# Row sums of a weight matrix: from two broadcast products to one transposing product and transfers through DRAM

## The diff under test

The eight row sums go into columns 16 to 23 of `bias`. One product with the identity transposes all 24 columns (bias and sums) into rows. ScalarE copies the rows, VectorE makes the low part, and transfers take it on: the rows go to DRAM as 1024 sums and are read back into all partitions (`w_sum`), and the high and low rows of the sums go to the rows 64, 65 and 96 of `b_lo`. `w_nat` has six buffers in place of three. The gate sums use a free part of `z_ps[2]`, and their product and that of the bias stand right ahead of the aggregation products.

```diff
@@ -43,12 +43,13 @@
 NG = CH // OG
 REP = P // K
 AGG_BANK = 2
-GS = 160
+GS = 256
 WB = 366
 HK = 4
 TS = 256
 ROW_HI, ROW_LO = 64, 96
-NAT = 3
+NAT = 6
+ROWS = TILES + KC
 
 
 G = 3
@@ -125,13 +126,11 @@
         w_lo = sb("w_lo", [P, KC * NCOL], F32R)
         nat_at = place()
         w_nat = sb("w_nat", [P, NAT, D])
-        w_sum = over("w_sum", [P, D], nat_at + 8192)
+        w_sum = over("w_sum", [P, D], nat_at + 4 * 3 * D)
         t_hi = {1: sb("t1_hi", [P, HK * WB], F32R), 2: sb("t2_hi", [P, HK * WB], F32R),
                 4: over("t4_hi", [P, HK * WB], nat_at, F32R)}
         t_lo = {1: sb("t1_lo", [P, HK * WB], F32R), 2: sb("t2_lo", [P, HK * WB], F32R),
                 4: over("t4_lo", [P, HK * WB], nat_at + 4 * HK * WB, F32R)}
-        r_col = sb("r_col", [P, KC])
-        r_diag = sb("r_diag", [P, KC, P])
         g_part = sb("g_part", [P, GZ])
         w_gate = sb("w_gate", [P, GZ])
         par_at = place()
@@ -180,9 +179,11 @@
         lora_t = sb("lora_t", [P, 2, P], F32R)
         lora_b = sb("lora_b", [P, 2, P], F32R)
         split2 = sb("split2", [P, 2, 2, ER], F32R)
-        bias_t_hi = sb("bias_t_hi", [TILES, P], F32R)
-        bias_t_lo = sb("bias_t_lo", [TILES, P], F32R)
-
+        bias_t_hi = sb("bias_t_hi", [ROWS, P], F32R)
+        bias_t_lo = sb("bias_t_lo", [ROWS, P], F32R)
+        bias_t_32 = sb("bias_t_32", [ROWS, P])
+
+        r_dram = nc.dram_tensor("row_sums", (KC, P), F32, kind="Internal").ap()
         z_ps = [ps(f"z_ps{g}") for g in range(G)]
         o_ps = [ps(f"o_ps{g}") for g in range(G)]
         t_ps = ps("t_ps")
@@ -250,13 +250,12 @@
         bb_lo = sem("bb_lo")
         last_hi = sem("last_hi")
         last_lo = sem("last_lo")
-        row_hi_ready = sem("row_hi_ready")
-        row_lo_ready = sem("row_lo_ready")
         wn_loaded = [sem(f"wn_loaded{n}") for n in range(NAT)]
         r_step = sem("r_step")
-        diag_step = sem("diag_step")
-        sum_mm = sem("sum_mm")
-        sum_ready = sem("sum_ready")
+        rows_copied = sem("rows_copied")
+        sums_spread = sem("sums_spread")
+        sums_out = sem("sums_out")
+        sums_shared = sem("sums_shared")
         b_hi_ready = sem("b_hi_ready")
         b_lo_ready = sem("b_lo_ready")
         x_hi_ready = sem("x_hi_ready")
@@ -381,8 +380,24 @@
                 load_xn(t + 1, 1 - parity)
                 load_rows(t + 1)
 
+            def spread_sums():
+
+                sp.wait_ge(main_done, 2 * G)
+                r_hi, r_lo = bias_t_hi[TILES:ROWS, :].bitcast(F32), bias_t_lo[TILES:ROWS, :].bitcast(F32)
+                for row, src in ((ROW_HI, r_hi), (ROW_HI + 1, r_hi), (ROW_LO, r_lo)):
+                    sp.dma_start(b_lo[row:row + 1, :].bitcast(F32), src).then_inc(sums_spread, 16)
+
+            def share_sums():
+
+                sp.wait_ge(sums_out, 16)
+                sp.dma_start(w_sum[:, :], r_dram.rearrange("n c -> (n c)").partition_broadcast(P)).then_inc(sums_shared, 16)
+
             sp.wait_ge(bias_t_lo_ready, 1)
+            sp.wait_ge(rows_copied, 1)
+            sp.dma_start(r_dram, bias_t_32[TILES:ROWS, :]).then_inc(sums_out, 16)
+            spread_sums()
             step(0, 1, keep=True)
+            share_sums()
             step(1, 0, keep=True)
             sp.wait_ge(x_lo_ready, 1)
             load_xt(4, 0)
@@ -447,17 +462,9 @@
             pool.wait_ge(consts, 9)
             nc.gpsimd.tensor_copy(expert_no[:, :], expert_i[:, :]).then_inc(expert_ready, 1)
 
-            def diagonal(n):
-                pool.wait_ge(r_step, n + 1)
-                nc.gpsimd.tensor_scalar(r_diag[:, n, :], ident[:, :], r_col[:, n:n + 1], None,
-                                        ALU.mult).then_inc(diag_step, 1)
-
             pool.wait_ge(consts, 8)
             pool.wait_ge(expert_ready, 1)
             nc.gpsimd.memset(lora_b[ROW_HI:P, :, :].bitcast(U32), 0).then_inc(row_zeroed, 1)
-            pool.wait_ge(row_zeroed, 1)
-            for n in range(KC):
-                diagonal(n)
 
 
         @block.scalar
@@ -498,19 +505,13 @@
             def row_sum(n):
                 act.wait_ge(wn_loaded[n % NAT], 16 * (n // NAT + 1))
                 nc.scalar.activation(w_nat[:, n % NAT, :], w_nat[:, n % NAT, :], ACT.Copy,
-                                     accum_out=r_col[:, n:n + 1]).then_inc(r_step, 1)
-
-            def sum_copy(h):
-                act.wait_ge(sum_mm, h + 1)
-                act.wait_ge(main_done, 2 * G)
-                cols = x_half(h)
-
-                nc.scalar.activation(b_lo[ROW_LO:ROW_LO + 1, cols], s_ps[ROW_LO:ROW_LO + 1, :],
-                                     ACT.Copy).then_inc(row_hi_ready, 1)
-                nc.scalar.activation(b_lo[ROW_HI:ROW_HI + 2, cols], s_ps[ROW_HI:ROW_HI + 2, :],
-                                     ACT.Copy).then_inc(row_hi_ready, 1)
-                nc.scalar.activation(w_sum[:, cols], s_ps[:, :],
-                                     ACT.Copy).then_inc(sum_ready, 1)
+                                     accum_out=bias[:, TILES + n:TILES + n + 1]).then_inc(r_step, 1)
+
+            def rows_copy():
+                act.wait_ge(bias_t_mm, 1)
+                src = s_ps[0:ROWS, TS:TS + P]
+                nc.scalar.activation(bias_t_32[:, :], src, ACT.Copy).then_inc(rows_copied, 1)
+                nc.scalar.activation(bias_t_hi[:, :], src, ACT.Copy).then_inc(bias_t_hi_ready, 1)
 
             def lora_copy(t):
 
@@ -529,8 +530,7 @@
                 x_high(j + parity, 1 - parity)
                 z_high(t, 0)
                 if sums:
-                    row_sum(KC - 1)
-                    sum_copy(0)
+                    rows_copy()
                 block_high(t, parity)
                 if not sums:
                     act.wait_ge(t_add, 6)
@@ -544,7 +544,6 @@
                     t_high(1, 1)
                 else:
                     act.wait_ge(t_add, 8)
-                    act.wait_ge(late_biased, 2)
                     t_high(4, 0)
                     t_high(4, 1)
 
@@ -579,16 +578,13 @@
                 n = AGG_BANK * OG
                 src = agg_banks[g][:, 0:n * TILES].rearrange("p (o t) -> p t o", o=n)
                 nc.scalar.activation(agg[:, :, n * g:n * (g + 1)], src, ACT.Copy).then_inc(agg_ready, 1)
+            nc.scalar.activation(w_gate[:, :], z_ps[2][:, GS:GS + GZ], ACT.Copy).then_inc(g_sum_ready, 1)
             act.wait_ge(zeros_ready, 2)
             act.wait_ge(agg_ready, NG // AGG_BANK)
             block_high(0, 0, first=True)
             for n in range(2 * PER_G + 1, PIECES):
                 w_high(n)
             z_high(0, 1, first=True)
-            act.wait_ge(g_sum_mm, 1)
-            act.wait_ge(bias_t_mm, 1)
-            nc.scalar.activation(bias_t_hi[:, :], s_ps[0:TILES, TS:TS + P], ACT.Copy).then_inc(bias_t_hi_ready, 1)
-            nc.scalar.activation(w_gate[:, :], s_ps[:, GS:GS + GZ], ACT.Copy).then_inc(g_sum_ready, 1)
             act.wait_ge(consts, 8)
             nc.scalar.activation(ident_r[:, :], ident[:, :], ACT.Copy).then_inc(ident_ready, 1)
             ratio_exp(0)
@@ -609,8 +605,8 @@
             row_sum(4)
             row_sum(5)
             row_sum(6)
+            row_sum(KC - 1)
             step(1, 0, sums=True)
-            sum_copy(1)
             step(1, 1)
 
             def zz_high(q, n, src, g):
@@ -744,14 +740,11 @@
                 nc.vector.tensor_tensor(xt_lo[:, parity, :], xt_raw[:, parity, :],
                                         xt_hi[:, parity, :].bitcast(F32), ALU.subtract).then_inc(x_lo_ready, 1)
 
-            def row_low(h):
-
-                cols = x_half(h)
-                dve.wait_ge(row_hi_ready, 2 * h + 1)
-                dve.wait_ge(sum_ready, h + 1)
-                nc.vector.tensor_tensor(b_lo[ROW_LO:ROW_LO + 1, cols], s_ps[ROW_LO:ROW_LO + 1, :],
-                                        b_lo[ROW_LO:ROW_LO + 1, cols].bitcast(F32),
-                                        ALU.subtract).then_inc(row_lo_ready, 1)
+            def rows_low():
+
+                dve.wait_ge(bias_t_hi_ready, 1)
+                nc.vector.tensor_tensor(bias_t_lo[:, :], bias_t_32[:, :], bias_t_hi[:, :].bitcast(F32),
+                                        ALU.subtract).then_inc(bias_t_lo_ready, 1)
 
             def gating(t):
                 base = GATE_STEPS * t
@@ -829,8 +822,7 @@
                 t = 2 * j + parity
                 z_low(t - 1, 2)
                 if late:
-                    row_low(1)
-                    dve.wait_ge(sum_ready, 2)
+                    dve.wait_ge(sums_shared, 16)
                     late_bias(0)
                     dve.wait_ge(evacuated, 2 * G)
                     late_bias(1)
@@ -838,10 +830,11 @@
                 if early:
                     t_sum(3, 0)
                 z_low(t, 0)
+                if early:
+                    rows_low()
                 block_low(t, parity)
                 add_out(j - 1 + parity, 1 - parity, first=early)
                 if early:
-                    row_low(0)
```

(48 more changed lines are left out.)

## The computation

```python
# x: (32, 64, 1024); cond_128: (32, 128)
h = gelu(cond_128 @ W0 + b0)
h = gelu(h @ W1 + b1)
att = softmax(h @ W2 + b2)                              # (32, 8)
agg_w = einsum('bk,koi->boi', att, weight[..., 0])      # (32, 64, 64)
agg_b = att @ bias_k                                    # (32, 64)
c = einsum('boi,bih->boh', agg_w, x) + agg_b[:, :, None]
xf = c.reshape(-1, 1024)                                # 2048 tokens
gate_probs = softmax(xf @ gate_W.T)                     # 8 experts
w, sel = top_k(gate_probs, 2); w = w / sum(w)
w_dense = zeros((T, 8)).at[arange(T)[:, None], sel].add(w)
h = einsum('td,erd->ter', xf, A) * (w_dense[:, :, None] * 2.0)
out = x + (xf @ W_base.T + einsum('ter,eor->to', h, B)).reshape(x.shape)
```

## Where the time went without the edit

| what | value |
| --- | --- |
| time, median of 3 runs | 241.25 us (240.57 to 243.03) |
| the profiled execution: its time, its span | 241.1 us, 239.4 us |
| TensorE (PE) busy | 234.2 us, 98% |
| VectorE (DVE) busy | 177.1 us, 74% |
| ScalarE (ACT) busy | 103.3 us, 43% |
| GpSimd (POOL) busy | 9.0 us, 4% |
| chain that ended last | PE 81%, DVE 9%, DMA 3%, ACT 3% |

### One profiled run, no edit

One profiled execution on the slowest core, in us unless ns is written; L12 is line 12 of the kernel. 1 busy time (PEld: TensorE's weight loads), 2 busy tenths in 40 slices (PEclk: granted clock), 3 DMA queues, 4 the chain that ended last, 5 costly groups with the idle time before them and its releaser, 6 DMA issues.

```text
span 239.4 us, 4133 instructions
## 1 busy us (share of the span) xinstructions
PE 234.2 (98%) x1382; PEld 228.9 (96%) x1382; DVE 177.1 (74%) x441; ACT 103.3 (43%) x228; POOL 9.0 (4%) x27
## 2 busy tenths in 40 slices
PE   8999999999999999999999999999999999999993
PEld 5899999999999999999999999999999999999993
DVE  3889866599999987795678765795678865885753
ACT  2598586836455314442254413442164323452120
POOL 4000034200000000000000000000000000000000
PEclk9999999999999999999999999999999999999998
DMA  6999958233440540058002740059001850055013
GB/s 186 404 403 304 409 186 292 100 117 147 178 176 0 178 177 0 3 204 322 0 3 80 271 177 0 0 176 321 30 0 49 271 206 0 1 174 178 3 56 119
DMA packets 12173, 35.31 MB, mean 148 GB/s; under 512 B 2560, under 2 KB 2944, under 8 KB 12160
## 3 DMA queue, kind: packets, MB, share of 16 engines
q1 hardware_dynamic: 12160, 35.15, 41.3%
HBM read 26.73 MB, written 8.39 MB: 147 GB/s over the span
## 4 chain that ended last, share of the span: by engine, by line
PE 81%; DVE 9%; DMA 3%; ACT 3%; issue 1%; SPq 1%; DVEq 0%; ACTq 0%
PE z_ps L1363 8%; PE z_ps L1365 8%; PE z_ps L1364 8%; PE s_ps L1340 3%; PE z_ps L1340 3%; PE z_ps L1339 3%; PE z_ps L1341 3%; PE s_ps L1339 3%; PE s_ps L1341 3%; PE s_ps L1364 3%; PE s_ps L1363 3%; PE s_ps L1365 3%; PE z_ps L1158 3%; PE z_ps L1159 3%; PE z_ps L1160 3%; DMA xt_raw<-xt_in 2%
## 5 line engine op out<-in xcount | busy, mean ns | idle before, releaser
L1158 PE MATMUL z_ps<-w_hi,xt_hi 128*128 128x366 f32 (+1 forms) x80 | 27.1, 338 | 0.0
L1159 PE MATMUL z_ps<-w_lo,xt_hi 128*128 128x366 f32 (+1 forms) x80 | 26.4, 330 | 0.0
L1160 PE MATMUL z_ps<-w_hi,xt_lo 128*128 128x366 f32 (+1 forms) x80 | 26.4, 330 | 0.0
L621 ACT ACTIVATE s_hi<-s_raw 128x512 fp32r<-128x512 f32 x24 | 15.0, 629 | 18.9 <-DVE s_raw L971 18.3
L975 DVE TENSOR_TENSOR s_lo<-s_raw,s_hi 128x512 fp32r<-128x512 f32 x24 | 16.1, 689 | 4.5 <-ACT s_hi L621 4.2
L617 ACT ACTIVATE z_hi<-z_ps 128x364 fp32r<-128x364 f32 (+1 forms) x12 | 5.7, 476 | 27.7 <-PE z_ps L1365 21.8
L1052 DVE TENSOR_TENSOR u<-u,z_ps 128x366 f32<-128x366 f32 x18 | 9.6, 534 | 9.5 <-PE z_ps L1365 9.5
L980 DVE TENSOR_TENSOR xt_lo<-xt_raw,xt_hi 128x1024 fp32r<-128x1024 f32 x11 | 13.4, 1222 | 3.6 <-ACT xt_hi L625 3.6
L1340 PE MATMUL s_ps<-w_lo,xt_hi 128*128 128x364 f32 x48 | 15.9, 331 | 0.0
L1339 PE MATMUL z_ps<-w_hi,xt_hi 128*128 128x364 f32 x48 | 15.9, 331 | 0.0
L1340 PE MATMUL z_ps<-w_lo,xt_hi 128*128 128x364 f32 x48 | 15.9, 331 | 0.0
(11 more groups left out here) (239 smaller groups left out, 673.6 us busy)
## 6 DMA issues: line engine op xcount, KB each, us to landing
x_nat<-x_in SPq DMA_DIRECT2D x16, 512.0 KB, 4.1
xt_raw<-xt_in SPq DMA_DIRECT2D x14, 512.0 KB, 4.1
out<-out_sb SPq DMA_DIRECT2D x14, 512.0 KB, 2.9
w_nat<-wn_in SPq DMA_DIRECT2D x8, 512.0 KB, 4.6
w_raw<-wext_in SPq DMA_DIRECT2D x8, 366.0 KB, 9.0
w_raw<-wext_in SPq DMA_DIRECT2D x4, 364.0 KB, 5.7
xt_raw<-xt_in SPq DMA_DIRECT2D x4, 256.0 KB, 4.9
out<-out_sb SPq DMA_DIRECT2D x2, 329.0 KB, 2.4
```

What stands on the lines that cost most here:

```text
L621: nc.scalar.activation(s_hi[n][:, :], s_raw[n % 2 if n != 4 else 1][:, :], ACT.Copy).then_inc(s_hi_ready, 1)
L1158: nc.tensor.matmul(dst, hi, w_cols(w_hi, g, k), start=(k == 0), stop=False)
L1159: nc.tensor.matmul(dst, hi, w_cols(w_lo, g, k), start=False, stop=False)
L1160: last = nc.tensor.matmul(dst, lo, w_cols(w_hi, g, k), start=False, stop=(k == KC - 1))
```

## Forecast, written ahead of the run

TensorE was taken to bound the kernel where the change acts, so queue time counts in full: 241.25 - 1.73 (row sums) - 0.4 (small products) = 239.1 us, stated as 239.0 us, 8 times in 10 between 237.9 and 240.7 us.

## On the chip

Change in run time: -1.1%.

The changed kernel takes 238.80 us (median of 4 runs, 238.73 to 239.06), the kernel before 241.08 us in the same comparison (4 runs, 240.57 to 243.03). The ratio is 0.9891 with a 95% interval from 0.9864 to 0.9919: 1.1% faster, between 0.8% and 1.4%.

What follows compares the result with a forecast made beforehand.

Steps and rivals of the forecast that it cites:

- Both row-sum terms: Two 512-column float32 products of the row sums on TensorE, removed: 0.86 us of queue each, 1.73 us for both.
- The small products: Small float32 products on TensorE, rearranged beside the aggregation and into one transposing product: claimed to save another 0.4 us.
- the three that went: Lone float32 products: bias 0.41 us busy, transposed bias 0.32 us start to start, gate sums about 0.35 us; some 1.1 us.
- the new transposing one: One added TensorE product transposing 24 columns, claimed to take about 0.35 us.
- the estimate of 0.2 us each: Bias and gate products placed directly beside the eight aggregation products: about 0.2 us each, by estimate.
- the copies of rows on ScalarE and the two subtractions on VectorE: Work that falls away on ScalarE and VectorE, claimed to be off the path; no saving counted.
- The danger that was named: ScalarE's eight sums or the transfers behind them come late: TensorE stands 3 to 5 us at one wait, about 243 us.
- the chances 0.42 and 0.53: Whole kernel: 0.42 for faster by over 1%, 0.53 for within 1%; slower by over 1% had 0.05.

## Review

### Why the prediction was right

- **What bounds the kernel.** The forecast said that TensorE's queue sets the time, so that every product taken out is paid back in full. This is the main cause of the gain: each of the two 512-column float32 products of the row sums took 0.86 us from the queue, 1.73 us of the 2.28 us that the medians fell by (241.08 - 238.80). With two stand-ins of the same size put into the changed kernel, and none of the old copies, each cost 0.87 us and the time rose to 240.44 us. Both row-sum terms were sized rightly.
- **The small products.** The forecast expected another 0.4 us from them, and this term was mis-sized. It put 1.1 us on the three that went, about 0.2 us on each of the two that now stand beside the aggregation, and 0.35 us on the new transposing one. By the starts, those that went gave back 0.52 + 0.75 = 1.27 us, and the new ones cost 0.76 us (the two together) and 0.50 us. The balance is zero. Moving only the bias and gate products in the kernel before took 241.40 us against 241.31 us, ratio 0.9989 (0.9962 to 1.0016). The larger part of the error is in the estimate of 0.2 us each, for which the forecast had no row. The rest is a price read from a pair: it took the transposed bias to stand alone and read 0.32 us to the next start, but a second float32 product stood right behind it; a lone one costs 0.51 us, because the first main product behind it also starts late.
- **What the sum left out.** The forecast put the copies of rows on ScalarE and the two subtractions on VectorE off the path, and so at nothing. They were not: before, the transposing product of tile 3 waited for VectorE. TensorE's timeline of the kernel before:

```profile
69.72 0.32 PE L1177 MATMUL o_ps<-z_lo,blk_hi 128*128 128x366 f32 x1
70.14 0.33 PE L1198 MATMUL t_ps<-ident_r,lora_split 128*128 128x128 f32 x1
```

  and its weight load in the same kernel, where the idle time does have a mark:

```profile
70.14 0.19 PEld L1198 LDWEIGHTS t_ps<-ident_r,lora_split 128*128 128x128 f32 x1 [0.41 <-DVE lora_split L795]
```

  The same product after:

```profile
68.03 0.33 PE L1166 MATMUL o_ps<-z_lo,blk_hi 128*128 128x366 f32 x1
68.19 0.22 PE L1187 MATMUL t_ps<-ident_r,lora_split 128*128 128x128 f32 x1
```

  It started 0.42 us behind its neighbour and now starts 0.16 us behind it; the products that follow gain 0.36 us. The chain that ended last in the kernel before (start, length, engine, tile, line) leads to this wait through the eighth row sum, ScalarE's copies of the first half of the sums and both subtractions of VectorE:

```profile
44.53 1.00 ACT w_nat L500 x2
...
46.82 0.60 ACT w_sum L512
47.58 0.26 ACT blk_hi L494
...
48.37 1.35 DVE out_sb L807 x3
49.75 0.70 DVE b_lo L752
...
58.58 0.70 DVE b_lo L752
59.31 1.30 DVE out_sb L811
60.62 1.17 DMA out<-out_sb
```

  VectorE's last gating step for tile 3 ended at 70.09 us before and at 67.07 us after, 1.1 us ahead of need. VectorE gained 3.0 us there against TensorE's 1.7 us: the gating of tile 2 already ended 2.2 us earlier (52.48 in place of 54.64 us), with the first copies and the first subtraction gone, and the second subtraction took 0.70 us ahead of the late bias of tile 0. The store behind that bias goes out 3.0 us earlier. The wait was gone in all three traces that had the change, the one with the stand-ins too, so it did not need the shorter queue, and it was still there when only the small products were moved (0.35 us of idle time at the weight load, in place of 0.41 us). Which of the lighter engines' savings did it is argued from the trace, not shown: taking 1.06 us of VectorE's work at the late bias of tile 1 left the wait as it was (241.45 us against 241.31 us), and taking as much ahead of the store of tile 0 let it go out earlier but it landed no earlier (241.62 us against 241.59 us).
- **A rest that is open.** From 70 us to the end the changed kernel gains another 0.35 us. The two other traces with the change in them show it too (0.36 us with the stand-ins, 0.35 us with three buffers), and the four built on the kernel before do not. The smaller scratch space for DMA alone does not bring it (241.51 us against 241.59 us). Part of it comes at one place in each round of the loop, every 27.2 us, where one main product starts about 0.02 us sooner behind its neighbour. Its cause was not found. So the sum came out right partly by luck: 0.4 us that were not there were made up by 0.36 us and 0.35 us that the forecast had not seen. The sum had a fall of 2.1 us from 241.25 us; beside the changed kernel the kernel before took 241.08 us, and the fall was 2.3 us.
- **The danger that was named.** Late row sums would hold TensorE at the transposing product. In the changed kernel the eighth sum ends at 40.2 us and the product starts at 42.65 us without a wait, near the 41 us and 42.5 us foreseen. The transfers had room too: the sums landed in all partitions 2.5 us before they were read. The six buffers bring the first of these: with three the product waited 1.3 us and the kernel took 241.45 us, as slow as the kernel before. The forecast had named 3 to 5 us for such a wait. The wait itself was 1.3 us; in the profiled execution TensorE's clock fell behind it and the loss came to 3.3 us, but in eight of the ten the mean granted clock (0.998 or more) leaves no room for such a fall, so it is not shown what makes up the 2.65 us of the median.
- **The size and the chances.** The time, 238.80 us, is 0.2 us from the 239.0 us forecast. The ratio, 0.9891, lies at the edge of 1% on which the chances 0.42 and 0.53 were split, and its interval (0.9864 to 0.9919) has that edge inside.

### What to carry to other kernels

Where TensorE runs back to back, price a product by start-to-start distances up to the second neighbour behind it, lone and in a run, and not by its busy time; a float32 product on a constant matrix that only spreads a result can be worth replacing by transfers, if these have slack (2.5 us here for the sums in all partitions). When a new product is made to wait for a producer on another engine, give that producer the buffers to finish early: a wait of 1.3 us cost 3.3 us in an execution where the clock fell behind it, and 1.3 to 1.8 us in the four fastest, where it did not (240.11 to 240.64 us against 238.80 us). And look at the idle marks of the weight loads: the table of waits for 0 to 90 us had no row for 0.4 us that TensorE really lost.

### What the runs showed of the hardware that was not expected

- In one traced execution, a wait of 1.3 us of a TensorE that had been busy for over 35 us was followed, about 1 us after it resumed, by some 3.5 us at a granted clock of 0.50, with main products 0.30 us apart in place of 0.17 us. The Trainium skill, page "TensorE: Matmul & The Clock Gate", section "What's actually happening", says that a clock gate set by how busy the array has been switches between 1.2 and 2.4 GHz. The trace agrees on the two levels. The fall is not the rule: of ten executions of that kernel only two had a mean granted clock below 0.998 (0.992 and 0.991). A wait of the same length just ahead of 6.37 us, behind the warm-up, brought no fall in the changed kernel: from 6.62 us on its main products start 0.17 us apart. (The recorded clock of the first 13.78 us is 1.00, but it reads 1.00 also where the warm-up products of 512 columns start 0.43 us apart, so there the starts decide.)
- A float32 product of 512 columns took 0.86 us, 1.7 ns a column; a product of float32r parts took 0.17 us for 366 columns, 0.46 ns a column. At these rates three float32r products, as this kernel makes for one float32 product, take 1.4 ns a column and are cheaper than one float32 product.
- A lone float32 product of 128 columns between float32r products took 0.50 to 0.51 us, two that stood together 0.75 us: the second of them (72 columns) took 0.24 us. Put ahead of the run of eight aggregation products, a product of 32 columns still took 0.38 us to the next start and one of 72 columns 0.25 us, so joining a run saved nothing that could be measured.
- The store of tile 0 (512 KB) landed about 3.3 us after its issue in the kernel before and in the changed kernel, and after 4.4 us in one trace in which it was issued 1.0 us earlier.
